# First nodes of 18 tiles in place of 20 in the attention loop on VectorE, and two setup operations moved to ScalarE

## The chip, the cores and the metric

The kernel runs on one core of a Trainium2 chip. Its time is device microseconds of one execution, and the number that is compared is the median of several executions. Before the change three executions took 4420.65, 4426.49 and 4426.41 us, so the median is 4426.41 us.

## The reference, cut to what matters

A graph of 3125 nodes with 64 features and 103,125 edges, sorted by target node, goes through four layers, each followed by a residual and a layer norm: a graph attention layer with four heads (scores, maxima, exponentials and weighted sums over the edges into each node), a propagation layer, an edge-network layer in three steps, and a second propagation layer.

```
attn = a_src_node[src] + a_dst_node[dst] + e_score
attn = exp(leaky(attn) - attn_max[dst])
out  = zeros(n, H, HD).at[dst].add(h[src] * (attn / attn_sum[dst])[:, :, None])
x    = layernorm(x + layernorm(out + h)) ; ...three more layers
```

## The kernel before, in words

Edges are handled in tiles of 512, 4 per partition, so there are 202 tiles. All edges of a tile go to a window of 20 target nodes (`W`), which begins at the tile's first node. These first nodes are whole numbers in one row of memory, `base_cur`, of 202 elements of 4 bytes.

**Setup** (`setup_phase`, L156 to L330) clears buffers, brings in the indices, turns them by matrix products into one column per group of four edges, and derives many forms of them. Nearly all of it is one list of operations on VectorE, in which each waits for the one before (`link`). The last of the list are L296 (`src_neg`), L297 (`src_h`, the source numbers less a constant, as 16-bit floats, 128x808 elements), L299 (`ident_bf`) and L300 (`ident_h`, the identity in 16 bits). ScalarE's block issues the transfers of the weights (L307) and then waits for them. A barrier of all engines ends this block, as it ends every block of the program. Two short blocks follow: products of the attention weights (L485 to L494) and the projection of the nodes, in which ScalarE copies (L428). `src_h` and `ident_h` are read much later, in the edge network.

**The attention loop** (`attention_phase`, L531 to L827) has a list of stages per engine, and each engine runs through it once per tile; `pipeline` (L48) writes it out. A stage with lag k works on tile t-k while stage 0 works on tile t. The body of a hardware loop holds ten tiles (`R = 10`), called a round here. Rounds 0 and 1 are written out ahead of the loop, rounds 2 to 19 are the loop, and round 20 is written out behind it.

- SyncE loads edge features and window rows.
- GpSimd gathers the rows of the source nodes, four indirect transfers per tile (L600). Tile t waits until tile t-10 has left its buffer (its `msg` at L688, its `masked` at L641).
- VectorE does, in this order per turn: counts (L650, lag 2), the exponent's difference (L681, 7), L675, `attend` (L636 to L643, lag 2, which waits for the gathered rows), maxima (L663, L670), the row maximum (L656), the weighting (L686 and L688, which wait for ScalarE's exponential), the build of comparison tiles (L623 to L629), and the sum into the accumulator (L696, lag 8).
- ScalarE and TensorE have lists of the same kind.

Four of VectorE's stages (lags 2, 4, 5 and 8) add to or read a window whose place is a first node. So ahead of every round VectorE's sequencer loads first nodes from `base_cur` into registers. `WindowBases.load` (L96 to L105) does this in one instruction, whose record stands at L103. Round i loads the elements from `10*i - back` on, `10 + back` of them. `back` is the ring's length, 10, where nothing else is given, so a full load is of 20 elements. What lies below element 0 or above 201 is left out. The element for a stage is `back + q0 - lag`, where q0 is the turn within the round.

Of the kernel before, what the change touches and what calls it, by code (L numbers as in the profile page):

```python
# [6 lines left out]
ALU = mybir.AluOpType  # L7
ACT = mybir.ActivationFunctionType
AX = mybir.AxisListType
P = 128  # L10
J = 4
# [124 lines left out]
def phase_semaphores(nc, ctx, tag=""):  # L136

    taken = []

    def sem(name):  # L140
        taken.append(nc.alloc_semaphore(name=name + tag))
        return taken[-1]

    def close():
        nc.clear_and_free_semaphores(taken)
        nc.all_engine_barrier()  # L146
    ctx.callback(close)
    return sem
# [7 lines left out]
def setup_phase(nc, S, G, x, src, dst, copies):  # L156
# [6 lines left out]
    TB = -(-S.T // P)  # L163
    with ExitStack() as ctx:
        sb = lambda name, shape, dt: ctx.enter_context(nc.sbuf_tensor(name, shape, dt))
        sem = phase_semaphores(nc, ctx)
# [7 lines left out]
        src_f, dst_f = G.src_f[:, 0:S.T, :], sb("dst_f", [P, S.T, J], F32)  # L174
# [2 lines left out]
        ps_top, ps_count, ps_base = (ctx.enter_context(nc.psum_tensor(n, [P, 512], F32)) for n in ("ps_top", "ps_count", "ps_base"))  # L177
        idx_clear, idx_in, x_in, x_clear, rows_ready, w_clear, w_in = (
            sem(n) for n in ("idx_clear", "idx_in", "x_in", "x_clear", "rows_ready", "w_clear", "w_in"))
        ident_z, ident_ok, iotas, turned, moved, vch, cols_ok, topped, base_ok, spread = (  # L180
            sem(n) for n in ("ident_z", "ident_ok", "iotas", "turned", "moved", "vch", "cols_ok", "topped", "base_ok", "spread"))
        last = S.TF - (TB - 1) * P
        with nc.Block() as block:
            @block.sync
            def _(sp):

                sp.wait_ge(idx_clear, 3)
                for k, a in enumerate((src, dst)):
                    for b in range(TB):
                        rows = min(P, S.TF - b * P)  # L190
                        sp.dma_start(rows_i[0:rows, k, b, :],
                                     a[b * P * CH:(b * P + rows) * CH].rearrange("(t e) -> t e", e=CH)).then_inc(idx_in, 16)
                    sp.dma_start(rows_i[last:last + 1, k, TB - 1, 0:S.TR],
                                 a[S.TF * CH:S.E].rearrange("(t e) -> t e", t=1)).then_inc(idx_in, 16)
                sp.dma_start(G.base_i[0:1, 0:S.TF],
                             dst[0:S.TF * CH].rearrange("(o t e) -> o t e", o=1, e=CH)[:, :, 0], allow_slow_non_contiguous=True).then_inc(idx_in, 16)
                sp.dma_start(G.base_i[0:1, S.TF:S.T], dst[S.TF * CH:S.TF * CH + 1].rearrange("(t e) -> t e", t=1)).then_inc(idx_in, 16)
                sp.wait_ge(x_clear, 2)
                sp.dma_start(G.x[:, 0:S.NF, :], x[0:S.NF * P, :].rearrange("(b p) c -> p b c", p=P)).then_inc(x_in, 16)
                sp.dma_start(G.x[0:S.NR, S.NF, :], x[S.NF * P:S.N, :]).then_inc(x_in, 16)  # L200
                sp.wait_ge(x_in, 32)
# [28 lines left out]
            def _(dve):  # L230
# [6 lines left out]
                link = Chain(dve, vch)  # L237
# [56 lines left out]
                link(dve.tensor_scalar(tmp[:, :, :], G.src_b[:, :, :], -float(P), None, ALU.mult))  # L294
                link(dve.tensor_tensor(G.src_r[:, :, :], src_f[:, :, :], tmp[:, :, :], ALU.add))
                link(dve.tensor_scalar(G.src_neg[:, :, :], G.src_r[:, :, :], -1.0, None, ALU.mult))  # L296
                link(dve.tensor_scalar(G.src_h[:, 0:S.T, :], src_f[:, :, :], -float(S.half), None, ALU.add))  # L297
                dve.wait_ge(ident_ok, 1)
                link(dve.tensor_copy(G.ident_bf[:, :], G.ident[:, :]))  # L299
                link(dve.tensor_copy(G.ident_h[:, :], G.ident[:, :]))  # L300

            @block.scalar
            def _(act):

                act.wait_ge(w_clear, 1)
                for dst_ap, src_ap in copies:
                    act.dma_start(dst_ap, src_ap).then_inc(w_in, 16)  # L307
                act.wait_ge(w_in, 16 * len(copies))

            @block.tensor  # L310
# [220 lines left out]
def attention_phase(nc, S, G, table0, tableA, edge_attr_16):  # L531
# [3 lines left out]
    R = 10  # L535
    assert S.NB * W <= 512
    with ExitStack() as ctx:
        sb = lambda name, shape, dt: ctx.enter_context(nc.sbuf_tensor(name, shape, dt))
        pb = lambda name, cols=512: ctx.enter_context(nc.psum_tensor(name, [P, cols], F32))
        sem = phase_semaphores(nc, ctx)  # L540
# [35 lines left out]
        with nc.Block() as block:  # L576
# [28 lines left out]
            def _(dve):  # L605

                link = Chain(dve, vch)
# [84 lines left out]
                def add(t, q, i):  # L692
# [1 line left out]
                    dve.wait_ge(added, t) if later(t, 1) else None  # L694
                    dve.wait_ge(summed, t + 1)
                    dve.tensor_tensor(window, window, ps_w[0:C0 + 1, 0:W], ALU.add).then_inc(added, 1)  # L696
                windows = WindowBases(nc, mybir.EngineType.DVE, S, G, R)

# [1138 lines left out]
def gnn_program(nc, x, src, dst, edge_attr_16, edge_attr_64, W_node, W_edge, attn_src, attn_dst, ln_gamma, ln_beta,  # L1839
# [13 lines left out]
    with ExitStack() as ctx:  # L1853
# [49 lines left out]
        with ExitStack() as edge_ctx:  # L1903
# [5 lines left out]
            with ExitStack() as first:  # L1909
                fsb = lambda name, shape, dt: first.enter_context(nc.sbuf_tensor(name, shape, dt))  # L1910
                G.iota_key, G.maxima = fsb("iota_key", [P, S.NB * W], F16), fsb("maxima", [H, S.NP], F32)
                G.src_r, G.src_b, G.src_neg = (fsb(n, [P, S.T, J], F32) for n in ("src_r", "src_b", "src_neg"))
                setup_phase(nc, S, G, x, src, dst, copies)
                attention_weights_phase(nc, S, G)
                project_phase(nc, S, G, "0", G.w0[0:D + 1, :], D + 2 * H, [(0, C0, table0), (C0, C0 + H, tableA)])
                passes = nc.values_load(G.control[0:1, 0:1], min_val=1, max_val=S.NW)
                sweeps = nc.values_load(G.control[0:1, 1:2], min_val=1, max_val=2)
                first_window_phase(nc, S, G, "M", [G.maxima[:, :]])
                with nc.Fori(0, sweeps):

                    first_window_phase(nc, S, G, "S", [G.acc[:, :], G.adj[:, :, :]])
                    with nc.Fori(0, passes):
                        attention_phase(nc, S, G, table0, tableA, edge_attr_16)
# [86 lines left out]
```

## Time and profile before

| what | us |
|---|---|
| median of three executions | 4426.41 |
| the profiled execution's own time | 4419.33 |
| its span, first to last instruction | 4417.4 |
| setup block, to the barrier | 0 to 54 |
| attention block | 109 to about 1225 |

A row of a timeline gives the start, the duration, the engine, the line, the operation and, in square brackets, the idle time of that engine just before it with what ended it. `DVE` is VectorE, `ACT` ScalarE, `POOL` GpSimd, `PE` TensorE; a trailing `q` (`DVEq`) is the engine's sequencer, which reads instructions, loads registers and branches, and may run ahead of its engine.

### The profile page before, as it was taken

What the parts mean: (1) busy time and instruction counts of PE and PEld (TensorE: products, weight loads), DVE (VectorE), ACT (ScalarE), POOL (GpSimd) and SP (SyncE); (2) the same over time, 40 slices, a digit from 0 to 9 for tenths busy, and PEclk for the clock granted to TensorE, in tenths of its full rate; (3) what the DMA queues carried; (4) which work ended last, traced back from release to release, by engine and by line L of the source; (5) the groups of instructions that cost most, each with busy time, mean ns of one, the idle gap of its engine ahead of it and who ended that gap; (6) DMA issues with size and microseconds to landing.
All of it is one profiled execution on the core that took longest, in us unless ns stands there. A gap on an engine that the chain in (4) does not pass through costs nothing. (4 is left out here: it accounts for less than half of the span.)

```text
span 4417.4 us, 121266 instructions
## 1 busy us (share of the span) xinstructions
PE 3749.7 (85%) x34827; PEld 3328.0 (75%) x34827; DVE 3018.8 (68%) x10410; ACT 1730.5 (39%) x5847; POOL 2737.4 (62%) x2878
## 2 busy tenths in 40 slices
PE   2788888888859699888887999999979999999877
PEld 1666666666759588887776888888858888888777
DVE  5778888888875667676766666666646666666465
ACT  0555555555521466662223333333333333333220
POOL 0777777777600377777764777777737777777600
PEclk9989999999969799999987999999969999999888
DMA  1222212221100244443324444444433333333200
GB/s 28 36 35 33 32 32 33 33 32 33 27 8 2 62 114 111 113 112 98 93 73 117 133 129 130 129 131 130 129 92 92 88 87 89 87 87 87 68 2 9
DMA packets 388542, 326.14 MB, mean 74 GB/s; under 512 B 183937, under 2 KB 338744, under 8 KB 388298
## 3 DMA queue, kind: packets, MB, share of 16 engines
q0 software_dynamic: 91136, 140.77, 15.2%
q1 hardware_dynamic: 294554, 182.28, 14.3%
q8 instruction: 76, 1.25, 0.1%
q14 instruction: 168, 1.38, 0.1%
q10 hardware_dynamic: 2608, 0.46, 0.1%
HBM read 248.49 MB, written 74.75 MB: 73 GB/s over the span
## 5 line engine op out<-in xcount | busy, mean ns | idle before, releaser
L600 POOL DMA_INDIRECT s_rows<-table,s_index x808 | 784.0, 970 | 304.9 <-issue 218.8
L1101 PE MATMUL ps_p<-parts,adj 128*128 128x192 bf16 (+1 forms) x3750 | 333.2, 249 | 65.5 <-DVE parts L1179 62.7
L1101 PEld LDWEIGHTS ps_p<-parts,adj 128*128 128x128 fp8e4 x3750 | 320.4, 118 | 78.3 <-issue 41.0
L783 PE MATMUL ps_counts<-s_ohkey,s_ohsrc 128*128 128x500 f16 x808 | 224.2, 403 | 106.8 <-issue 106.3
L721 ACT ACTIVATE s_away<-iota_p,src_neg 128x128 f16<-128x128 f16 x808 | 255.4, 386 | 0.0
L629 DVE TENSOR_SCALAR s_ohkey<-iota_key,s_key 128x500 f16<-128x500 f16 x808 | 241.2, 359 | 0.0
L650 DVE TENSOR_TENSOR adj<-adj,ps_counts 128x500 f32 x202 | 134.2, 664 | 117.6 <-issue 115.6
L765 PE MATMUL ps_turned<-iota_key,iota_p 128*128 128x256 f16 x1212 | 181.8, 291 | 37.7 <-PEq L146 37.7
L783 PEld LDWEIGHTS ps_counts<-s_ohkey,s_ohsrc 128*128 128x128 f16 x808 | 74.6, 109 | 163.9 <-issue 124.6
L1427 POOL DMA_INDIRECT e_rows1A<-src_table,e_index1A x164 | 155.8, 950 | 50.0 <-issue 49.1
L1427 POOL DMA_INDIRECT e_rows0A<-src_table,e_index0A x164 | 154.8, 944 | 50.5 <-issue 45.7
L1427 POOL DMA_INDIRECT e_rows2A<-src_table,e_index2A x160 | 151.3, 946 | 48.8 <-issue 45.7
L1427 POOL DMA_INDIRECT e_rows3A<-src_table,e_index3A x160 | 150.9, 943 | 48.8 <-issue 48.2
L765 PEld LDWEIGHTS ps_turned<-iota_key,iota_p 128*128 128x128 f16 x1212 | 126.5, 104 | 56.4 <-issue 37.9
L1427 POOL DMA_INDIRECT e_rows0C<-table_c,e_index0C x116 | 111.2, 959 | 70.9 <-ACT e_index3C L1550 35.9
L1427 POOL DMA_INDIRECT e_rows0B<-src_table,e_index0B x116 | 110.1, 949 | 69.5 <-ACT e_index3B L1550 34.4
L741 ACT ACTIVATE s_mdiag<-stack_id,s_mcol 80x20 f32<-80x20 f32 x202 | 62.5, 309 | 199.2 <-DVE s_mcol L656 198.9
L824 PEld LDWEIGHTS ps_sums<-s_oh,s_msg 128*69 128x69 f32 x1616 | 135.6, 151 | 1.5 <-DVE acc L696 0.6
L656 DVE TENSOR_REDUCE s_mcol<-ps_masked 80x1 f32<-80x512 f32 x202 | 135.9, 673 | 0.8 <-PE ps_masked L801 0.5
L801 PEld LDWEIGHTS ps_masked<-ident,s_masked 128*80 128x80 f32 x808 | 98.8, 126 | 48.8 <-issue 10.6
L824 PE MATMUL ps_sums<-s_oh,s_msg 128*69 128x20 f32 x1616 | 133.5, 219 | 0.5 <-DVE acc L696 0.5
L726 ACT ACTIVATE s_ohsrc<-s_away 128x512 f16<-128x512 f16 x202 | 127.2, 630 | 17.0
(941 smaller groups left out, 13359.2 us busy)
## 6 DMA issues: line engine op xcount, KB each, us to landing
s_rows<-table,s_index POOLq DMA_INDIRECT x808
adj<-turned_counts SPq DMA_DIRECT2D x27, 357.2 KB
s_ea<-in_edge_attr_dram SPq DMA_DIRECT2D x201, 32.0 KB
e_ea0A<-in_edge_attr_dram SPq DMA_DIRECT2D x41, 128.0 KB
features<-e_featT_0A SPq DMA_DIRECT2D x41, 128.0 KB
features<-e_featT_1A SPq DMA_DIRECT2D x41, 128.0 KB
e_ea1A<-in_edge_attr_dram SPq DMA_DIRECT2D x40, 128.0 KB
e_ea2A<-in_edge_attr_dram SPq DMA_DIRECT2D x40, 128.0 KB
```

Source lines behind the costliest of these rows:

```text
L600: pool.indirect_dma_start(rows[q][:, j, :], None, table0, bass.IndirectOffsetOnAxis(ap=index[q][:, j:j + 1], axis=0)).then_inc(rows_in[q], 16)
L629: ins = dve.tensor_scalar(ohkey[q][j][:, :], G.iota_key[:, :], key[:, bass.ds(t, 1), j], None, ALU.is_equal)
L650: dve.tensor_tensor(window, window, ps_a[:, 0:S.NB * W], ALU.add).then_inc(adj_ok, 1)
L656: dve.reduce_max(mcol[q][:, :], ps_m[0:H * W, :], axis=AX.X).then_inc(mcol_ok, 1)
L721: ins = act.activation(away[q][:, j, :], G.iota_p[:, :], ACT.Abs, bias=G.src_neg[:, bass.ds(t, 1), j])
L726: act.activation(ohsrc[q][:, :, :], away[q][:, :, :], ACT.Relu, bias=1.0, scale=-1.0).then_inc(src_ok, 1)
L765: pe.matmul(out, G.iota_p[:, :], G.iota_key[:, 0:columns], start=True, stop=True)
L783: ins = pe.matmul(ps_a[:, 0:S.NB * W], ohsrc[q][:, j, :], ohkey[q][j][:, :], start=(j == 0), stop=(j == J - 1))
L801: ins = pe.transpose(ps_m[0:H * W, j * P:(j + 1) * P], masked[q][:, j, :, :].rearrange("p h w -> p (h w)"), G.ident[:, :])
L824: ins = pe.matmul(ps_w[0:C0 + 1, 0:W], msg[q][:, j, :], oh[q][:, j, :], start=(j == 0), stop=(j == J - 1))
L1101: ins = pe.matmul(ps[n % NPS][:, 0:n_cols], weights[:, b, m * P:(m + 1) * P], parts[(k - 1) % 2][:, b, 0:n_cols], start=(b == 0), stop=(b ...
L1427: pool.indirect_dma_start(rows[q][:, j, :], None, table, bass.IndirectOffsetOnAxis(ap=index[q][:, j:j + 1], axis=0)).then_inc(rows_in[q], 16)
```

## The change

The load ahead of each round takes its elements from `10*i - 8` on, 18 of them, in place of 20 from `10*i - 10` on. Eight is the largest lag that needs a first node. The arithmetic on the windows stays as it is. The two operations that made `src_h` and `ident_h` leave VectorE's list in the setup. ScalarE does them behind its issue of the weights: it waits for the identity and copies it, waits until the turned indices have all been moved, computes `src_h` with an activation that adds a constant, and waits for both by a new semaphore.

```
+        halved = sem("halved")
@@ setup_phase, VectorE
-                link(dve.tensor_scalar(G.src_h[:, 0:S.T, :], src_f[:, :, :], -float(S.half), None, ALU.add))
                 dve.wait_ge(ident_ok, 1)
                 link(dve.tensor_copy(G.ident_bf[:, :], G.ident[:, :]))
-                link(dve.tensor_copy(G.ident_h[:, :], G.ident[:, :]))
@@ setup_phase, ScalarE
                     act.dma_start(dst_ap, src_ap).then_inc(w_in, 16)
+                act.wait_ge(ident_ok, 1)
+                act.copy(G.ident_h[:, :], G.ident[:, :]).then_inc(halved, 1)
+                act.wait_ge(moved, 2 * TB * J)
+                act.activation(G.src_h[:, 0:S.T, :], src_f[:, :, :], ACT.Copy, bias=-float(S.half)).then_inc(halved, 1)
+                act.wait_ge(halved, 2)
                 act.wait_ge(w_in, 16 * len(copies))
@@ attention_phase, VectorE
-                windows = WindowBases(nc, mybir.EngineType.DVE, S, G, R)
+                windows = WindowBases(nc, mybir.EngineType.DVE, S, G, R, 8)
```

## Rows read from the trace of the kernel before

**Rows 1.** Busy time in the attention block: PE, PEld, DVE, ACT, POOL, clock, DMA share, GB/s.
```profile
109.00:1225.00 1116.00, 939.05 (x7264) 746.20 (x7264) 903.10 (x3848) 597.23 (x2222) 784.06 (x809) 0.90 0.20 32
```
**Rows 2.** What VectorE waited for in the attention block: total us, times, longest.
```profile
DVE adj L650 <- issue: 115.6, 19, 8.5
DVE ps_vector L686 <- ACT s_msg L750: 25.1, 29, 1.2
```
**Rows 3.** Timeline, VectorE between rounds: branch into round 3; gaps of rounds 2, 6, 7.
```profile
L68 DVEq COMPARE_BRANCH  x1: 69/69/69, 265.9 to 265.9; - x1
...
216.57 0.68 DVE L650 TENSOR_TENSOR adj<-adj,ps_counts 128x500 f32 x1 [3.30 <-issue]
...
438.29 0.68 DVE L650 TENSOR_TENSOR adj<-adj,ps_counts 128x500 f32 x1 [8.41 <-issue]
...
490.84 0.68 DVE L650 TENSOR_TENSOR adj<-adj,ps_counts 128x500 f32 x1 [4.78 <-issue]
```
**Rows 4.** The register loads: ns (min/median/max), start; rounds 0, 1, 2, 3, 20.
```profile
L103 DVEq TENSOR_LOAD <-base_cur x1: 1087/1087/1087, 116.2 to 116.2; - x1
...
L103 DVEq TENSOR_LOAD <-base_cur x1: 1366/1366/1366, 159.3 to 159.3; - x1
...
L103 DVEq TENSOR_LOAD <-base_cur x1: 4504/4504/4504, 211.8 to 211.8; - x1
...
L103 DVEq TENSOR_LOAD <-base_cur x1: 1362/1362/1362, 270.0 to 270.0; - x1
...
L103 DVEq TENSOR_LOAD <-base_cur x1: 2746/2746/2746, 1195.4 to 1195.4; - x1
```
**Rows 5.** A load of 11 elements, from element 24 on, in the edge network.
```profile
L103 DVEq TENSOR_LOAD <-base_cur x1: 1298/1298/1298, 2482.2 to 2482.2; - x1
```
**Rows 6.** What VectorE waited for in 161 to 212 us; then the gathers of that stretch.
```profile
DVE s_rows L636 <- DMA s_rows<-table,s_index: 4.8, 7, 0.9
...
L600 POOL DMA_INDIRECT s_rows<-table,s_index x40 | 40.3, 1008 | 12.2 <-issue 11.9 <-ACT s_index L713 0.3
```
**Rows 7.** Timeline: last gather and attend of tile 10, then of tile 27.
```profile
169.09 0.99 POOL L600 DMA_INDIRECT s_rows<-table,s_index  x1 [0.31 <-issue]
...
171.60 0.17 DVE L636 TENSOR_TENSOR s_rows<-ps_scores,s_rows 128x16 f32<-128x16 f32 x1 [0.29 <-DMA s_rows<-table,s_index]
...
257.32 0.94 POOL L600 DMA_INDIRECT s_rows<-table,s_index  x1 [0.30 <-issue]
...
262.41 0.15 DVE L636 TENSOR_TENSOR s_rows<-ps_scores,s_rows 128x16 f32<-128x16 f32 x1
```
**Rows 8.** VectorE's waits for the exponential: 430 to 486 us, behind round 6's gap.
```profile
DVE ps_vector L686 <- ACT s_msg L750: 0.8, 1, 0.8
```
**Rows 9.** Timeline of the setup's end and of the projection's start.
```profile
51.92 0.58 DVE L297 TENSOR_SCALAR src_h<-src_f 128x808 f16<-128x808 f32 x1
52.54 0.23 DVE L299 CAST ident_bf<-ident 128x128 bf16<-128x128 f32 x1
52.80 0.23 DVE L300 CAST ident_h<-ident 128x128 f16<-128x128 f32 x1
...
56.15 1.28 ACT L428 ACT_TABLE_LOAD   x1 [56.15 <-PEq L146]
...
56.88 0.85 PE L402 MATMUL ps_t<-ident,x 128*64 128x128 f32 x3 [1.82 <-DVE xT L456]
57.45 0.58 ACT L428 COPY xT<-ps_t 64x128 f32<-64x128 f32 x3
```
**Rows 10.** Setup: ScalarE's last issue, VectorE's first use of moved indices; then ScalarE's prices.
```profile
31.17 0.47 ACTq L307 DMA_DIRECT2D weights<-in_L_gnn_edge_W_dram  x1
...
44.93 0.58 DVE L285 CAST src_i<-src_f 128x808 int32<-128x808 f32 x1
...
L721 ACT ACTIVATE s_away<-iota_p,src_neg 128x128 f16<-128x128 f16 x808 | 255.4, 386 | 0.0
L726 ACT ACTIVATE s_ohsrc<-s_away 128x512 f16<-128x512 f16 x202 | 127.2, 630 | 17.0
```

## The prediction

> **What bounds the kernel now.** The chain of waits follows only the last norm here, so I read by block. The busy times of the attention block [rows 1] show TensorE at 939 us and VectorE at 903 us of 1116. TensorE's part holds dummy products written to keep it awake, so its share doesn't name it as the bound. The waits of VectorE do [rows 2]: of the 213 us in which it is idle, 115.6 lie in 19 gaps ahead of L650, the first stage of a round, and they are put down to "issue", the engine's own sequencer. Within a round VectorE hardly waits. The timeline [rows 3] then shows the gaps: 8.41 us ahead of round 6, 4.78 us ahead of round 7. Each has two parts. The sequencer branches back at 265.9 and starts the register load of round 3 at 270.0 [rows 3, 4], so some 4 us pass first (3.7 to 4.1 over the rounds), which the change doesn't touch. Then comes the load, and VectorE starts 0.25 us or so behind its end (round 2: the load ends at 211.8+4.5 = 216.3, L650 starts at 216.57 behind a gap of 3.30).
>
> **What a load costs.** The reader should see in [rows 4] that equal loads don't cost the same. Twenty elements take 1.366 us in round 1 and 1.362 in round 3, but 4.504 in round 2. All 18 loads of the loop alternate so: even rounds 4.50 to 4.51 (nine), odd rounds 1.34 to 1.36 (nine). Round i starts at element 10i-10. For odd i that is a multiple of four, for even i it is two more than one. Round 20, 12 elements from 190 on (again two over), takes 2.746. So two forms:
>
> - start not on a multiple of four: (4.504-2.746)/8 = 0.220 us an element, so 18 cost 4.504-2x0.220 = 4.06.
> - start on a multiple of four: elements go four at a time. Ten take 1.087 (two groups, two singles), eleven 1.298 [rows 5] (one single more, 0.21), twenty 1.36 (five groups). With 0.21 a single, a group costs (1.36-1.087+0.42)/3 = 0.23, and the fixed part is 0.20. Eighteen, four groups and two singles, cost 0.20+0.93+0.42 = 1.55.
>
> **Part 1, the loads.** The new start is 10i-8. For even i (12, 32, ...) that is a multiple of four, for odd i (22, 42, ...) two over. So the change swaps which rounds are cheap:
>
> - round 0: unchanged, ten from 0.
> - round 1 (from 2, clipped by nothing): 1.366 to 4.06, +2.70.
> - round 2: 4.504 to 1.55, -2.95.
> - odd rounds 3 to 19, nine: 1.36 to 4.06, +2.70 each.
> - even rounds 4 to 18, eight: 4.50 to 1.55, -2.95 each.
> - round 20, now ten from 192, as cheap as round 0's: 2.746 to 1.087, -1.66.
>
> *What is exposed.* In the loop VectorE is the bound, so a gap is on the path. A little comes back: behind the 8.41 gap the wait for ScalarE's exponential is 0.8 us [rows 8], where the longest of its kind, behind the short gaps, is 1.2 [rows 2]. So I count 2.70 as 2.3 and 2.95 as 2.55. Nine odd rounds +20.7, eight even rounds -20.4: together +0.3. Round 20: -1.66, less 0.3 of the same kind, -1.4.
>
> *Rounds 1 and 2* are another regime. In 161 to 212 us VectorE waits 4.8 us, seven times, for gathered rows, while GpSimd's gathers run without a pause but their own 0.3 us of issue [rows 6]. There the gathers set the pace. The 2.70 us at the start of round 1 (it would end at 163.4 in place of 160.7) is taken out of these 4.8 us of waiting: cost 0, at worst 2.7. Round 2's gap of 3.30 us [rows 3] then shrinks to 0.35. Will VectorE run into the gathers instead? Where it waits, attend starts 2.51 us behind the last gather (tile 10: 171.60-169.09). At its least distance in round 2 (tile 27) it is 262.41-257.32 = 5.09 [rows 7]. Taking 2.95 off leaves 2.14, 0.4 short. So 2.55 of the 2.95 stays. Behind round 3, whose gap grows, the distance is over 8 us, and gathers no longer matter.
>
> Attention in sum: 0 - 2.55 + 0.3 - 1.4 = -3.6 us.
>
> **Part 2, the setup.** The operations of VectorE's list start 0.62 us apart at L297 and 0.26 us at L299 and L300 [rows 9], and the list is what the barrier waits for. Without two of them it ends 0.62+0.26 = 0.88 us sooner. ScalarE is free: its last issue ends at 31.6, and the moves that L297's source needs are done before VectorE's 44.93 [rows 10]. The copy costs 0.39 or less (an activation of 128 columns), `src_h` by (630-386)/384 = 0.64 ns a column beyond 128 about 0.82 us; even at 630x808/512 = 0.99 it ends near 46.2, six us ahead of the barrier. Were the cover gone, it would cost up to 1.4. The new waits hold back on ScalarE only its final wait for the weights; all its issues are ahead of them, and SyncE's and GpSimd's queues aren't passed. One semaphore more is cleared, which I put at 0 (0 to 0.1, VectorE's smallest steps here being 0.17 apart or more).
>
> The first activation of the program now stands in the setup, and so does its table load of 1.28 us, which today starts at 56.15 and ends just ahead of the first copy at 57.45 [rows 9]. In the setup it is hidden. But the copy needs TensorE's first product, which starts at 56.88 (three take 0.85, one 0.28), so it gains at most 0.3; I take 0.1.
>
> *Sum:* -3.6 - 0.9 - 0.1 = -4.6 us. Against the profiled execution's own 4419.33 us (span 4417.4) that is 4414.7. The median of the runs shown, 4426.41, stands 7.1 above that execution, and one of its three runs stands at 4420.65, so runs of one program differ by 6 us. I forecast the median: 4426.4 - 4.6 = **4421.8 us**. A difference under 0.2% (8.9 us) is about what a measurement of this kernel can't tell from none, so this forecast is "no change".
>
> **A rule weighed.** The Trainium skill, "Runtime: NRT & Kernel Launch", section "Instruction fetch mechanics", puts a register load at about 200 ns a register even in bulk. The row of round 2 agrees (0.220), the row of round 1 doesn't (20 in 1.366, 68 ns each). The same section says that a taken branch whose target isn't held must wait for a fetch, and the 4 us behind the branch agree. What the first would give here is rival 1.
>
> **Rivals.**
>
> 1. *Every load gets cheaper by two elements at 0.22 us*, wherever it starts: -0.44 each, 19 loads -8.4, setup -1.0: -9.4, 4417. For it: the slow loads. Against it: the same instruction, same registers, took 1.36 and 4.50 in turn, which only the start can explain.
> 2. *The fast form is lost for loads of 18* (slower). The place is every even round: 18 isn't a multiple of four, and if the fast form needed that, even rounds would take 4.06 (-0.44 each), odd ones +2.7 as above. Nine odd rounds +20.7, eight even -3.5, round 2 -0.4, round 20 -0.4 (ten elements), setup -1.0: +15.4, 4442. It decides if one full slow load stands in an even round. Against it: ten and eleven elements took 1.087 and 1.298 [rows 4, 5], which 0.22 an element doesn't give.
> 3. *The gathers speed up in round 1.* Forty gathers there take 1008 ns on average [rows 6], where a single one of the even pace shown takes 0.94 [rows 7]: 40x0.07 = 2.7 us. If they are stretched by meeting VectorE's work in a fixed phase, VectorE 2.7 us later breaks that phase, and up to 2.7 comes off: -7.3, 4419. The Trainium skill's "SBUF — State Buffer" tells of a port pair that VectorE and GpSimd lock against each other; whether these stretches are that, no row shows.
> 4. *The code moves.* VectorE's instruction stream gets shorter ahead of the loops, ScalarE's longer. ScalarE's exponential is late once a round, 25.1 us in 29 waits [rows 2]. If that comes from its own branch and hangs on where the code lies, it may shrink or grow by half: +-12 us on top of the forecast.
>
> **How the numbers follow.** Forecast 0.62, rival 1 0.08, rival 2 0.08, rival 3 0.12, rival 4 0.10. The forecast's own range is -7.3 to -1.9 us (round 1 fully exposed) and 3 us of spread of medians each way: 4416 to 4428. The range given, 4412 to 4431, takes in rivals 1 and 3 and the smaller half of rival 4; rival 2 stays out. Faster by over 0.2%: rival 1 0.05, rival 3 0.04, rival 4 0.05, the forecast's edge 0.03: 0.17. Slower: rival 2 0.08, rival 4 0.03, 0.11. Within: 0.72.
>
> **What would show it.** L103's record in rounds 2, 4, ...: 1.5 to 1.6 us, in rounds 1, 3, ...: 4.0 to 4.1; round 20 1.09. Gaps ahead of L650 of about 7.5 us in odd rounds and 5.4 in even ones, in sum 115 or so again, the 2.7 of round 1 among them. VectorE's wait for rows in 161 to 212 us down from 4.8 to near 2. The setup's last VectorE operation at 52.15 in place of 53.03, the table load inside the setup. A slow even round or a fast odd one would make the first step wrong; a change of L686's waits by more than 5 us would be rival 4.

## The result, and the profile after

The changed kernel takes 4348.0 us, the median of four executions (4343.66 to 4351.42), against 4423.53 for the kernel before (four executions). The ratio is 0.9832, with a 95% interval from 0.9814 to 0.985: 1.7% faster, about 75 us, where 4.6 were forecast. It lies below the range given.

These are lines of the profile's page of the changed kernel: the span, the queue `q14`, which brings in instructions (packets, MB, share), and the gathers.

```profile
span 4346.0 us, 121249 instructions
...
q14 instruction: 84, 0.69, 0.1%
...
L604 POOL DMA_INDIRECT s_rows<-table,s_index x808 | 775.1, 959 | 246.9 <-issue 216.1
```

What VectorE waited for in the attention block of the changed kernel; L654 is what L650 was in [rows 2]:

```profile
DVE adj L654 <- issue: 49.7, 20, 4.0
DVE ps_vector L690 <- ACT s_msg L754: 18.5, 26, 1.2
DVE s_rows L640 <- DMA s_rows<-table,s_index: 10.7, 7, 2.6
```

The gaps put down to "issue" fell from 115.6 to 49.7 us. They were forecast at 115. That is 66 of the 71 us by which the span fell. The sequencer's records between rounds say which part of a gap went (branch, load and first stage of round 7, then the load of round 8):

```profile
L68 DVEq COMPARE_BRANCH  x1: 56/56/56, 463.9 to 463.9; - x1
...
L103 DVEq TENSOR_LOAD <-base_cur x1: 4065/4065/4065, 464.3 to 464.3; - x1
...
468.64 0.68 DVE L654 TENSOR_TENSOR adj<-adj,ps_counts 128x500 f32 x1 [3.83 <-issue]
...
L103 DVEq TENSOR_LOAD <-base_cur x1: 1579/1579/1579, 516.9 to 516.9; - x1
```

The loads are as forecast, 4.06 us from a start two over and 1.58 from a multiple of four. But the load now starts 0.4 us behind the branch, where [rows 3, 4] show 4.1 (265.9 to 270.0). Over the 17 taken branches the time from branch to load fell from 65.7 to 6.6 us in sum, 3.5 us each. Another 6 us are gone ahead of the branch: the sequencer now reaches it 0.92 us before VectorE runs dry, and reached it 0.57 us before (medians of the 17). The instruction queue tells what these times were. In the attention block, 109 to 1225 us, its line reads first for the kernel before, then for the changed one:

```profile
q14 instruction: 101, 0.83, 0.3%
```
```profile
q14 instruction: 18, 0.15, 0.0%
```

83 packets of 8.2 KB fewer. Within the hardware loop the two differ wholly: in 250 to 1080 us the kernel before moves 76 packets, five a round, and the changed kernel not one. The kernel before fetched VectorE's loop body anew in every round.

The gathers' line holds one thing more: GpSimd's idle time ahead of them is 246.9 us, and it is 246.9 or 247.0 in every kernel with a short gap, so it is the 0.3 us between two gathers and nothing else. Before, it was 304.9, so 58 us of it were waits for a free buffer. In the changed kernel the gathers run without a wait, 775.1+246.9 = 1022 us, and are almost as slow as VectorE. They don't set the pace yet. Where VectorE has to wait for rows, attend starts 2.5 us behind the last gather of its tile [rows 7]; at the loop's end, for tile 201, it starts 11.3 us behind:

```profile
1128.75 0.94 POOL L604 DMA_INDIRECT s_rows<-table,s_index  x1 [0.30 <-issue]
...
1140.07 0.16 DVE L640 TENSOR_TENSOR s_rows<-ps_scores,s_rows 128x16 f32<-128x16 f32 x1
```

So VectorE could gain some 9 us more before it ran into the gathers. (In the kernels below with short gaps and the same order of work this distance is 8.7 to 12.5 us.)

The setup went about as forecast. VectorE's list ends at 52.05, and the two moved operations and the table load are hidden (timeline of the changed kernel; to be held against [rows 9]):

```profile
31.96 1.28 ACT L308 ACT_TABLE_LOAD   x1 [31.96 <-issue]
44.83 0.88 ACT L310 ACTIVATE src_h<-src_f 128x808 f16<-128x808 f32 x1 [11.27 <-DVE dst_f L282]
...
51.82 0.23 DVE L299 CAST ident_bf<-ident 128x128 bf16<-128x128 f32 x1
...
56.37 0.69 ACT L432 COPY xT<-ps_t 64x128 f32<-64x128 f32 x3 [10.66 <-PE ps_t L406]
```

### The profile page after: what moved, and what is told of

It is laid out like the page before. It is cut to its first block and busy times, and to the rows that moved or that the text cites. A ratio compares the mean times of both kernels' runs of the same rounds, so it can differ in the third digit from the quotient of the medians.

```text
span 4346.0 us, 121249 instructions
## 1 busy us (share of the span) xinstructions
PE 3731.5 (86%) x34827; PEld 3317.3 (76%) x34827; DVE 3021.8 (70%) x10408; ACT 1731.1 (40%) x5849; POOL 2727.9 (63%) x2878
## 5 line engine op out<-in xcount | busy, mean ns | idle before, releaser
L604 POOL DMA_INDIRECT s_rows<-table,s_index x808 | 775.1, 959 | 246.9 <-issue 216.1
L787 PE MATMUL ps_counts<-s_ohkey,s_ohsrc 128*128 128x500 f16 x808 | 214.6, 389 | 39.7 <-issue 39.2
L654 DVE TENSOR_TENSOR adj<-adj,ps_counts 128x500 f32 x202 | 134.1, 664 | 51.7 <-issue 49.7
L787 PEld LDWEIGHTS ps_counts<-s_ohkey,s_ohsrc 128*128 128x128 f16 x808 | 72.7, 107 | 92.5 <-issue 49.7
```

Source lines behind the costliest of these rows:

```text
L604: pool.indirect_dma_start(rows[q][:, j, :], None, table0, bass.IndirectOffsetOnAxis(ap=index[q][:, j:j + 1], axis=0)).then_inc(rows_in[q], 16)
L654: dve.tensor_tensor(window, window, ps_a[:, 0:S.NB * W], ALU.add).then_inc(adj_ok, 1)
L787: ins = pe.matmul(ps_a[:, 0:S.NB * W], ohsrc[q][:, j, :], ohkey[q][j][:, :], start=(j == 0), stop=(j == J - 1))
```

## The experiments

**The theory.** The code comes in pieces, one to a packet. If an instruction takes 64 bytes, a piece of 8 KB is 128 instructions; whether it is, the runs below test. I counted where the loop body stands in VectorE's compiled code: in the kernel before it is 344 instructions, the branch included, from place 617 on; in the changed kernel 343 from place 615 on (two fewer in the setup, and one register operation fewer in the body). The traces agree on the lengths: from one back branch to the next they hold 344 and 343 records of VectorE and its sequencer. A slot is a place within a piece, from 0. If the pieces in memory have their borders 64 places off (the runs below fix this number), the body before began in slot 41 of a piece, and its last instruction, the back branch, stood alone in slot 0 of a fourth piece. In the changed kernel it ends in slot 125 of the third. The theory is that a body in three pieces stays in the sequencer, while one that touches a fourth is fetched anew at each branch. I call these the fast and the slow form of the kernel. The first rival was that 18 registers in place of 20 shorten the gap, the second that the setup's edit does.

**One edit at a time.**

```
# loads only                              # setup only
-windows = WindowBases(nc, DVE, S, G, R)  -link(tensor_scalar(G.src_h...)), -link(tensor_copy(G.ident_h...))
+windows = WindowBases(nc, DVE, S, G, R, 8)   + the same two on ScalarE
```

> Only the loads change (18 elements from 10i-8); the setup stays as before. The attention loop's body on VectorE gets one instruction shorter (343 for 344, the branch counted), and starts where it did, 617 instructions into VectorE's code. Theory (the body now lies so that it fits into what the sequencer holds, in pieces of 128 instructions of 8 KB, three of them; before, it touched four and was fetched anew at every taken branch, some 4 us in each of 17 rounds): this kernel lies on the edge, fast (about 4350 us, no 4 us between branch and load, 84 packets of 8 KB on the instruction queue) or slow (about 4422 us, 168 packets), by whether the body's start lies 41 instructions into its piece or more. Rival 1 (18 registers in place of 20 is itself what shortens the gap): 4349 us. Rival 2 (the two operations that left VectorE's setup did it): 4422 us.

Measured: 4344.08 us, ratio 0.9824 (0.9796 to 0.9853), 83 packets.

> Only the two operations of the setup move to ScalarE; the loads are of 20 elements as before. The body has 344 instructions and starts two instructions earlier (615). Theory of pieces: fast (about 4353 us, 84 packets) if the start of before lay 41 or 42 into its piece, slow (about 4422 us) if it lay 43 in, where both edits are needed. Rival 1 (fewer registers): 4422 us. Rival 2 (the setup's edit): 4350 us.

Measured: 4348.97 us, ratio 0.9836 (0.9807 to 0.9864), 84 packets. Each edit alone brings the whole gain, and the two don't add up. The first takes an instruction out of the body, the second two out of what stands ahead of it. Either moves the back branch across the border. So neither rival holds alone, and by the theory the start of before lay in slot 41.

**Moving the code without the change.**

```
+        spare = sem("spare")
+                for _ in range(4):            # 95 in the other kernel, on the code of before
+                    dve.sem_inc(spare, 1)
                 dve.wait_ge(idx_in, 16 * (2 * (TB + 1) + 2))
```

> The changed kernel with increments of a spare semaphore on VectorE in the setup, where it waits for the indices anyway; its loop body starts three instructions later (618). Theory of pieces: the body touches a fourth piece again, the 4 us come back in each of the 17 taken branches, about 4348+68 = 4416 us, 168 packets, with the loads still of 18 elements at 1.57 and 4.05 us. Rivals 1 and 2 (registers, setup): 4348 us as the changed kernel.

Measured: 4413.41 us, ratio 0.999 (0.9977 to 1.0003), 168 packets. (Of k increments the code shows k-1 instructions more, in this and the next kernels.)

> The kernel before with increments of a spare semaphore on VectorE in the setup's idle time; its loop body, of 344 instructions and with loads of 20 elements, starts 94 instructions later (711), which is just past the next border of 128. Theory of pieces: the 4 us are gone, 84 packets, about 4353 us, though nothing of the change is in it. Rivals 1 and 2: 4423 us as before.

Measured: 4350.55 us, ratio 0.9839 (0.9811 to 0.9868), 84 packets. The full gain comes without any line of the change, which neither rival allows, and three instructions ahead of the loop take it from the changed kernel. VectorE's gap lines of the two, the changed kernel with three more instructions first:

```profile
DVE adj L657 <- issue: 114.1, 20, 8.0
```
```profile
DVE adj L653 <- issue: 51.5, 19, 4.5
```

**How large a piece is, and where its other border lies.**

> The changed kernel with the loop body 147 instructions later (762, 343 long), by increments of a spare semaphore while VectorE waits for the indices in the setup. With pieces of 128 instructions and the border that the four runs fix (the body's place plus 64), it starts at slot 58 of its piece and touches four: about 4416 us, 168 packets on the instruction queue. Rival: pieces of 256 instructions, of which the body may touch two: it starts at slot 58 of 256, ends at slot 400 of 512, and is fast, about 4349 us, 84 packets.

Measured: 4395.6 us, ratio 0.9946 (0.9923 to 0.9969), 171 packets. It is in the slow form, so pieces of 256, of which this body would touch only two, are out. But it is 18 us faster than the changed kernel with three more. That I had not expected.

> The kernel before with its loop body (344 long, loads of 20) 86 instructions later: it starts in the last slot of a piece (703+64 = 767 = 5x128+127) and touches four pieces: slow, about 4421 us, 168 packets. If what counts is only where the body ends, it is fast, about 4350 us.

Measured: 4453.08 us, ratio 1.0075 (1.0052 to 1.0097), 168 packets. Slow, and 33 us slower than the kernel before, for 86 instructions that run while VectorE waits for the indices.

> One instruction more than in the run beside it: the body of the kernel before starts in the first slot of a piece (704+64 = 768 = 6x128) and touches three: about 4351 us, 84 packets. If the border lies elsewhere, it goes as its neighbour.

Measured: 4348.52 us, ratio 0.9835 (0.9807 to 0.9864), 83 packets. One increment of a semaphore more, and the kernel is 105 us faster. Branch and load of the two, in the same region of the loop, 86 more first, then 87 more:

```profile
L68 DVEq COMPARE_BRANCH  x1: 62/62/62, 488.8 to 488.8; - x1
...
L103 DVEq TENSOR_LOAD <-base_cur x1: 1347/1347/1347, 494.4 to 494.4; - x1
```
```profile
L68 DVEq COMPARE_BRANCH  x1: 56/56/56, 467.1 to 467.1; - x1
...
L103 DVEq TENSOR_LOAD <-base_cur x1: 1351/1351/1351, 467.6 to 467.6; - x1
```

The two borders, at the body's end (places 959 and 960) and at its start (703 and 704), are 256 apart and both fit pieces of 128 with the same 64. Pieces of 64 would fit them too, but not the next kernel: its body would touch six of them, as the fast ones do, and it is slow.

**The slow form has prices of its own.**

> The kernel before with its loop body 40 instructions later: it starts in slot 81 of its piece and ends in slot 40 of the fourth. Slow: 168 or more packets. From branch to load the time was 3.7 to 4.1 us where the body ends in slot 0 of the fourth piece (the kernel before), 3.0 where it ends in slot 16, 5.5 where it starts in slot 127. If an end deep in the fourth piece lets the fetch of the first begin sooner: 3.0 us or less, total about 4395 to 4408 us. If the slot doesn't matter, 4420 us.

Measured: 4398.5 us, ratio 0.9954 (0.9939 to 0.9969), 169 packets, 3.0 us from branch to load by the median of 17 turns.

All kernels with the same order of work together. The times are medians of two to nine executions, and "branch to load" is the median of the 17 turns of one:

| kernel | body starts at | long | first slot | last slot, piece | packets | branch to load, us | us |
|---|---|---|---|---|---|---|---|
| before, 86 more | 703 | 344 | 127 | 86, fourth | 168 | 5.5 | 4453 |
| before | 617 | 344 | 41 | 0, fourth | 168 | 3.8 | 4420 to 4424 |
| changed, 3 more | 618 | 343 | 42 | 0, fourth | 168 | 3.8 | 4413 |
| before, 40 more | 657 | 344 | 81 | 40, fourth | 169 | 3.0 | 4399 |
| changed, 147 more | 762 | 343 | 58 | 16, fourth | 171 | 3.1 | 4396 |
| before, 94 more | 711 | 344 | 7 | 94, third | 84 | 0.4 | 4351 |
| setup only | 615 | 344 | 39 | 126, third | 84 | 0.4 | 4349 |
| before, 87 more | 704 | 344 | 0 | 87, third | 83 | 0.4 | 4349 |
| changed | 615 | 343 | 39 | 125, third | 84 | 0.4 | 4348 |
| loads only | 617 | 343 | 41 | 127, third | 83 | 0.4 | 4344 |

The expectation of a shorter wait for an end deep in the fourth piece was met, though slot 40 is hardly better than slot 16. Where the branch stands in slot 0, the 0.35 us ahead of it come on top, 6 us in 17 turns: the sequencer reaches it 0.57 us before VectorE runs dry in those two kernels, and 0.92 in the kernels with 40 and 86 more. Why the wait behind the branch is shorter is argued, not shown: with the end some instructions into the piece, the fetch that runs ahead of the code may have begun sooner and be out of the way at the branch. A start in the last slot costs most, perhaps since the next piece is needed at once.

**What sets the pace next.** The next three kernels ran beside each other, against 4418.84 us for the kernel before.

> The changed kernel itself, beside the next two on one chip: about 4348 us, ratio 0.983.

Measured: 4347.46 us, ratio 0.9844 (0.9825 to 0.9863).

> Loads of 18 alone, setup as before, once more. If the 0.9 us that the setup's two operations are worth reaches the end, it is 1 us above the changed kernel (4349); the 4344 measured first is then spread. If the gathers set the pace of the attention loop now, the two differ by what the gathers happen to take, within 5 us.

Measured: 4343.4 us, ratio 0.9834 (0.982 to 0.9848). The intervals overlap. The setup's 1 us doesn't show in the total, and whether loads alone are faster than both edits stays open.

```
+                link(dve.tensor_copy(own[:, :, 0:R], G.base_cur[0:1, 2:2 + R * rounds].rearrange("o (r c) -> o r c", c=R)))
+                link(dve.tensor_copy(own[:, :, R:R + 8], G.base_cur[0:1, 2 + R:2 + R + R * rounds]...[:, :, 0:8]))
...
+            cells, missing = self.room[0:1, bass.ds(2 * self.ring * i, count)], 0
```

> The changed kernel in which the first nodes of rounds 1 to 19 are copied once per pass into a row of their own, 20 places per round, so that each load of 18 starts on a multiple of four; one clearing in the setup goes to GpSimd, which keeps the loop body within three pieces (616, 344 long, its last instruction in the last slot). All loads should take 1.57 us, ten of them 2.5 us less than in the changed kernel. If VectorE still sets the pace of the loop: 4348-10x2.5+1 = 4324 us. If the gathers set it now (GpSimd never waits for VectorE in the changed kernel's trace but for its own 0.3 us of issue): 4343 to 4349 us, no change, and VectorE's waits for gathered rows grow by what the gaps lose.

Measured: 4372.05 us, ratio 0.9892 (0.9876 to 0.9908). Neither case of the expectation. The loads did what they should (1.56 to 1.58 us each, and the gaps at issue fell), yet the kernel is 25 us slower than the changed one beside it. VectorE's waits, and the gathers' line (mean in ns):

```profile
DVE s_rows L649 <- DMA s_rows<-table,s_index: 60.1, 90, 2.4
...
DVE adj L663 <- issue: 26.1, 19, 1.5
...
L608 POOL DMA_INDIRECT s_rows<-table,s_index x808 | 800.0, 990 | 247.0 <-issue 237.8
```

VectorE lost 24 us of gaps and gained 50 us of waiting for rows. Here the gathers do set the pace: for the last tile attend starts 3.1 us behind its last gather. And a gather takes 990 ns on average, where it takes 959 in the changed kernel (over the whole loop; the 984 and 952 of the next expectation are of 220 to 1110 us), 808x0.031 = 25 us. That the total grew by as much is in part chance: with VectorE closer behind the gathers the loop's last work ends only 17 us later than in the changed kernel's trace, and the other 8 us lie behind the loop, where the traces of all these kernels differ by up to 11 us.

```
-  [(2, add_counts), (7, exponent), (6, mask_maxima), (2, attend), (4, merge), (5, take_maxima), (3, reduce), (7, weigh), (0, build), (8, add)]
+  [(2, add_counts), (7, exponent), (6, mask_maxima), (2, attend), (0, build), (4, merge), (5, take_maxima), (3, reduce), (7, weigh), (8, add)]
```

> As the kernel whose loads all start on a multiple of four (4372 us), with one thing changed: VectorE builds its comparison tiles right behind attend, which waits for the gathered rows, and no longer 3 us later. There VectorE waited 60 us for rows, and a gather took 984 ns on average, where it takes 952 in the changed kernel: 0.032x808 = 26 us. Theory (where VectorE waits for each gather, its work falls on the same moment of every gather, and one of four is stretched from 0.94 to about 1.4 us): with the work moved against the gathers, the stretched share changes, and the total with it: each 10 ns of the mean is 8 us. If the comparison tiles are what stretches and now fall on another moment, a mean near 950 ns and 4345 us; if they fall on one again, 980 ns or more and 4370 us or more. Rival (the stretch has nothing to do with where VectorE's work falls): 984 ns and 4372 us, unchanged within 4 us.

Measured: 4355.67 us, ratio 0.986 (0.9844 to 0.9877), a mean of 967 ns:

```profile
L608 POOL DMA_INDIRECT s_rows<-table,s_index x808 | 781.0, 967 | 246.9 <-issue 219.1
```

The same work in another order is 16 us faster (4354.09 to 4361.68 us, against 4367.37 to 4376.29), and the gathers' mean fell by 23 ns, 808x0.023 = 19 us. The rival, no change, is out: where VectorE's work falls against the gathers bears on how long they take. Which of its operations stretches them isn't shown. No run here is faster than the changed kernel by more than the intervals leave open.

## Why the prediction was wrong

- **"Some 4 us pass first, which the change doesn't touch."** This step failed, and it accounts for nearly all of the miss, some 65 of 74 us. I read the 4 us as a constant of the branch, although I had named a fetch as what they may be. They were the fetch of a body that just touched a fourth piece, and both edits move its end out of it. The gap lines give 114.1-49.7 = 64 us for it, from the same source with three instructions more; the totals give 4413-4348 = 65. Of the rest, 3 us are the median of before, which a fourth execution lowered.
- **Rival 4, "the code moves",** named the moving of code, but looked for its effect on ScalarE and gave it at most 12 us. That it was on the list at all didn't help the forecast. The price should have been read from the row of the gaps: 17 branches of 4 us are 68 us, and the prediction had each of these numbers. By the prediction's own sign, L686's waits changed by more than 5 us (25.1 to 18.5). But ScalarE's code isn't the cause: in the kernel before with 94 or 87 instructions more on VectorE, ScalarE's code is the same and they are 15 us. In the kernels of the table they are 14 to 19 us in the fast form and 20 to 26 in the slow one.
- **The loads.** Right in each term within 0.04 us: 4.04 to 4.07 us in odd rounds, 1.57 to 1.59 in even ones, 1.08 in round 20. Starting places decide which form a load takes. Rival 1 (0.44 us less everywhere) and rival 2 (fast form lost for 18) are both out by these records.
- **The setup.** 0.88 us forecast; VectorE's list ends 0.98 us sooner (53.03 to 52.05), and ScalarE's first copy comes 1.08 us sooner (57.45 to 56.37), of which 0.98 is the list and 0.1 the table load, the 0.1 as forecast. `src_h` took 0.88 us on ScalarE, forecast 0.82.
- **The sum itself.** The changed kernel held in the slow form took 4413.41 us against 4419.98, -6.6 us with an interval of -0.2% to 0.0 (about -10 to +1), for a forecast of -4.6. Its gaps ahead of the rounds sum to 114.1 us, for 115 forecast. So the total agrees with the terms that were worked out, though it hardly tells them from nothing, and the gaps bear them out. What was missing was worth fourteen times as much.
- **Rival 3, the gathers in round 1.** Right at most in small part. In 161 to 212 us VectorE's 4.8 us of waiting for rows [rows 6] are gone (near 2 were forecast), and the mean gather fell from 1008 to 948 ns. But it fell without the load's change too. These are the gathers of the changed kernel, then of the kernel before with 87 instructions more, whose load of round 1 is as short as ever:

```profile
L604 POOL DMA_INDIRECT s_rows<-table,s_index x41 | 38.9, 948 | 12.5 <-issue 11.3 <-DVE s_masked L645 0.9 <-DVE s_msg L692 0.3
```
```profile
L603 POOL DMA_INDIRECT s_rows<-table,s_index x41 | 39.5, 963 | 12.5 <-issue 11.6 <-DVE s_msg L691 0.9
```

  In this stretch the five kernels that were run with loads of 20 have means of 963 to 979 ns and wait 1.1 to 2.9 us, and the six traces with the changed kernel's loads have 947 to 959 ns and wait at most 0.6 us. So the later load is worth some 15 ns of the 60, under 1 us in 41 gathers. Why the kernel before had 1008 stays open.

  The Trainium skill, "SBUF — State Buffer", section "Who interferes with whom", tells of an exclusive lock on a port pair between VectorE and GpSimd; the two runs with moved work agree with a stretch that hangs on the moment, and don't show the port.
- **Fetching.** The Trainium skill, "Runtime: NRT & Kernel Launch", section "Instruction fetch mechanics", says that a taken branch out of the pages that are held forces a fetch. The traces agree with this, with 3.5 us a branch behind it. It gives refills of 16 KiB, 256 instructions; here VectorE's packets are of 8.2 KB and its borders lie 128 apart, so the measurement decides.

## What to carry to other kernels

Where a hardware loop's body is a few hundred instructions long, look at the time from the back branch to the first instruction of the next turn, and at the packets of the instruction queue within the loop's stretch. If packets flow in every turn, count the body and where it starts. A few instructions more or fewer ahead of the loop can be worth more than the change one wants to measure, so compare changes with the body on the same side of the border. And when a gap in one engine closes, ask whose pace comes next: here the gathers were 9 us away, and loads that were 24 us faster in sum then made the kernel slower.

## What the hardware showed that I had not expected

- VectorE's sequencer held a body of 344 instructions in three pieces of 128, but not one that touched a fourth with a single instruction. The time from the taken branch to the next load was then 3.0 to 5.5 us, by where the ends lay, with five packets of 8.2 KB, for 0.4 us and none in the fast form.
- A register load of 20 elements took 1.36 us from a multiple of four elements (16 bytes) and 4.50 from two over.
- The gathers' mean was 959, 967 and 990 ns in three kernels with the same gathers, and the order of VectorE's work against them is what differed between the last two.
